# Edge pass of a graph attention kernel: destination rows brought once per node tile, edges and masks issued from ScalarE's queue

## The chip, the cores and the metric

The kernel runs on one core of a Trainium2 chip, as one program. The metric is the device time of one execution in microseconds; the median of three executions stands for a kernel. The profile is one further execution taken by the hardware profiler. PE is TensorE, DVE is VectorE, ACT is ScalarE, POOL is GpSimd, SP is SyncE, which only issues DMAs here.

## The reference

One graph transformer layer on 6250 nodes of 256 features with 100,000 edges sorted by destination. The part that the change touches is the edge attention:

```python
h = (x @ W.T).reshape(n, H, D)                      # H = 8 heads of D = 32
alpha = jnp.einsum('ehd,hd->eh', h[src], a_src) + jnp.einsum('ehd,hd->eh', h[dst], a_dst)
enc = jax.nn.relu(edge_attr @ edge_W.T + edge_b).reshape(-1, H, D)
alpha = alpha + jnp.sum(enc * h[dst], axis=-1)
alpha = jnp.where(alpha >= 0, alpha, 0.2 * alpha)
ex = jnp.exp(alpha - segment_max(alpha, dst)[dst])
attn = ex / jnp.maximum(segment_sum(ex, dst)[dst], 1e-10)
out = segment_sum(h[src] * attn[..., None], dst)
```

The layer adds a linear attention over all nodes and ends with a mixture of experts (eight, two a node). Those stages are not changed.

## The kernel before

Stages follow each other with a barrier between: edge tables, node rows, linear attention, the edge pass (`edge_pass`), then routing and experts. `node_rows` writes for every node tile of 128 nodes a row block `hd_parts`: the destination rows split into three bf16 parts of 264 columns, 198 KB a tile.

The edge pass walks over 440 pairs of visits. A visit is 128 edges whose destinations lie in one node tile; a pair (256 edge places, `EW`) belongs to one tile. Eight pairs make a batch (`PB`), so there are 55 batches (`NBATCH`); batches 3 to 53 run in a loop of 17 turns with three batches each. Since the edges are sorted, many pairs in a row share a node tile; there are 49 tiles (`NT`). Which tile a pair belongs to is packed in words of four (`nt_words`), read by `node_tiles` into registers.

The batch is pipelined over three ages. For batch n PE computes the edge encoding (`encode`, L820) and picks each edge's destination row with a one-hot matrix (`fetch`, L833); ACT applies the relu (`encoded`, L755); DVE multiplies both and sums per head (`multiply` L914, `reduce` L919). For batch n-1 the logits, segment maxima and exponentials are made. For batch n-2 DVE weighs the gathered source rows (`weigh`, L927), ACT makes one-hot rows of local destinations (`distances` L763, then `hot_rows` L770), PE sums into node rows (`collect`, L845), and DVE adds these to an accumulator (`accumulate`, L937). POOL gathers the source rows by indirect DMA (L731), three batches deep.

Each engine runs its own queue in the written order. A batch has four quarters q of two pairs. On ACT a quarter is: `encoded` of its first pair, two `distances`, `encoded` of its second pair, two `distances`, `hot_rows`. On PE it is: encode and fetch of the first pair, encode and fetch of the second, one small product, then `collect` of two pairs, which waits for the quarter's `hot_rows` and `weigh`. `encode` of a pair waits until `encoded` has emptied its one PSUM buffer.

SP's queue brings everything but the source rows, batch by batch: `bring_nodes` waits for the product that frees a slot (`hd_done`) and brings one tile per pair into `hd[p]`, four slots; `bring_edges` brings the edge attributes (`ea_t`) and the local destinations spread to all partitions (`loc_row`) for half a batch; the segment masks come once a batch. A wait of PE on `hd_in[p]` guards each fetch.

## Time and profile before

| | before |
|---|---|
| runs, us | 3001.26, 3004.57, 2993.13 (median 3001.26) |
| profiled execution, us | 2998.54 |
| its span, us | 2996.8 |
| PE busy, us (share) | 2154.9 (72%) |
| DVE busy | 1867.8 (62%) |
| ACT busy | 1167.7 (39%) |
| POOL busy | 1310.0 (44%) |
| hardware queue of SP | 233.71 MB, 26.2% of 16 engines |
| gathers' queue | 152.05 MB, 21.1% |
| mean granted TensorE clock | 0.908 of full speed |

The span is the time from the first to the last instruction; 1.7 us of the execution lie around it. The edge pass is the stretch from about 450 to 1765 us. Busy shares over the whole span mix stages with different limits, so for the change only rows of that stretch count. Idle time is given with what ended it: an engine's line that released it, a DMA, or "issue" where nothing in the profile did.

### The profile page before, as it was taken

Reading aid. Unit: us, or ns where it says so; the run is one execution under the profiler, and the core shown is the slowest. Engines: PE = TensorE matmul, PEld = TensorE weight load, DVE = VectorE, ACT = ScalarE, POOL = GpSimd, SP = SyncE. Lnnn points to the kernel's source line nnn. Section 1 sums busy time; section 2 is a strip of 40 time slices with the busy share of each in tenths; the row PEclk is TensorE's granted clock in tenths of the full one; section 3 lists DMA queues with packets and bytes.
Section 4 is the critical chain, followed back from the end, with each engine's and each line's share of the span. In section 5 each row is a group of like instructions: output and inputs, shape, how many; then the busy total and the mean of one; then the engine's idle time right before and its main releaser. Section 6 shows DMA issues by size and latency. Waiting matters only on the chain. (4 is left out here: it accounts for less than half of the span.)

```text
span 2996.8 us, 53986 instructions
## 1 busy us (share of the span) xinstructions
PE 2154.9 (72%) x10731; PEld 1557.1 (52%) x10732; DVE 1867.8 (62%) x4136; ACT 1167.7 (39%) x3064; POOL 1310.0 (44%) x1307
## 2 busy tenths in 40 slices
PE   0394605777777777777777764424999999999996
PEld 0263404555555555555555544423666666666664
DVE  4678488989898899898998896410333223333221
ACT  0263533555555555454545551122333333333221
POOL 3021007777777777777777751174111111111111
PEclk9997957999999999999999995566999999999998
DMA  7237227766666666666666644273122221122223
GB/s 179 79 140 191 80 86 212 197 185 196 191 194 189 192 194 193 193 191 195 192 194 191 195 128 129 91 257 144 30 32 32 32 32 31 31 32 32 32 32 105
DMA packets 259035, 393.19 MB, mean 131 GB/s; under 512 B 44366, under 2 KB 207289, under 8 KB 258679
## 3 DMA queue, kind: packets, MB, share of 16 engines
q1 hardware_dynamic: 189803, 233.71, 26.2%
q0 software_dynamic: 62768, 152.05, 21.1%
q10 hardware_dynamic: 6348, 6.40, 0.7%
q14 instruction: 106, 0.87, 0.1%
q8 instruction: 10, 0.16, 0.0%
HBM read 315.93 MB, written 82.50 MB: 133 GB/s over the span
## 5 line engine op out<-in xcount | busy, mean ns | idle before, releaser
L731 POOL DMA_INDIRECT rows<-h_rows,row_idx x880 | 956.8, 1087 | 310.9 <-issue 264.9
L845 PE MATMUL ps_sum<-weighted,onehot_f 128*128 128x264 f32 x1760 | 493.6, 428 | 327.9 <-ACT onehot_f L770 251.9
L845 PEld LDWEIGHTS ps_sum<-weighted,onehot_f 128*128 128x128 f32 x1760 | 341.0, 204 | 416.6 <-DVE acc L937 249.1
L755 ACT ACTIVATE enc<-ps_enc 128x512 f32<-128x512 f32 x440 | 261.7, 595 | 637.5 <-PE ps_enc L820 620.1
L1754 POOL DMA_INDIRECT node_out<-e_out,node_row x105 | 162.8, 1551 | 743.1 <-ACT e_out L1839 735.5
L833 PE MATMUL ps_hd<-hd,onehot 128*128 128x264 bf16 x2640 | 379.1, 281 | 24.2 <-DVE prod L914 12.2
L1804 PE MATMUL e_ps_y<-w_t,hidden_t 128*128 x1680 | 390.7, 385 | 0.8 <-ACT hidden_t L1849 0.8
L1786 PE MATMUL e_ps_h<-w_t,e_rows_t 128*128 x840 | 380.7, 596 | 0.4 <-ACT e_rows_t L1831 0.4
L1908 DVE TENSOR_SCALAR hidden_t<-e_ps_ht,b_cols 128x128 f32<-128x128 f32 x420 | 118.3, 345 | 354.0 <-PE e_ps_ht L1795 354.0
L1804 PEld LDWEIGHTS e_ps_y<-w_t,hidden_t 128*128 128x128 f32 x1680 | 310.5, 190 | 51.4 <-issue 1.0
L914 DVE TENSOR_TENSOR prod<-enc,ps_hd 128x528 f32<-128x528 f32 x440 | 307.1, 699 | 38.1 <-PE ps_hd L833 32.9
L927 DVE TENSOR_TENSOR weighted<-rows,ex 128x1056 f32<-128x1056 f32 x220 | 275.0, 1250 | 55.3 <-issue 55.2
L833 PEld LDWEIGHTS ps_hd<-hd,onehot 128*128 128x128 bf16 x2640 | 261.7, 100 | 73.6 <-issue 22.1
L763 ACT ACTIVATE away<-iota_row,local_col 128x128 f32<-128x128 f32 x880 | 299.7, 391 | 0.2
L919 DVE TENSOR_REDUCE alpha<-prod 128x32 f32<-128x1056 f32 x220 | 273.9, 1245 | 0.1
L1839 ACT ACTIVATE e_out<-e_ps_y,row_weight 128x256 f32<-128x256 f32 x105 | 49.8, 475 | 527.6 <-PE e_ps_y L1804 527.6
L820 PE MATMUL ps_enc<-enc_w,ea_t 128*128 128x256 bf16 x880 | 176.8, 284 | 89.5 <-DMA ea_t<-ea_part_rows 86.5
L1903 DVE COPY hidden<-e_ps_h 128x512 f32<-128x512 f32 x105 | 72.6, 692 | 261.5 <-PE e_ps_h L1786 261.5
L1786 PEld LDWEIGHTS e_ps_h<-w_t,e_rows_t 128*128 128x128 f32 x840 | 152.3, 191 | 153.4 <-issue 153.1
L937 DVE TENSOR_TENSOR acc<-acc,ps_sum 128x264 f32 x440 | 186.2, 423 | 4.6 <-DVE acc L937 2.5
L820 PEld LDWEIGHTS ps_enc<-enc_w,ea_t 128*128 128x128 bf16 x880 | 73.7, 101 | 184.2 <-DMA ea_t<-ea_part_rows 87.2
L770 ACT ACTIVATE onehot_f<-away 128x512 f32<-128x512 f32 x220 | 138.5, 630 | 19.1 <-PE ps_sum L845 0.5
(350 smaller groups left out, 2591.0 us busy)
## 6 DMA issues: line engine op xcount, KB each, us to landing
hd<-hd_part_rows SPq DMA_DIRECT2D x440, 198.0 KB
loc_row<-local_rows SPq DMA_DIRECT2D x110, 256.0 KB
w_in<-in_W SPq DMA_DIRECT2D x16, 1024.0 KB
rows<-h_rows,row_idx POOLq DMA_INDIRECT x880
list_rows<-zero_rows SPq DMA_DIRECT2D x53, 260.0 KB, 7.2
e_rows<-list_rows SPq DMA_DIRECT2D x106, 130.0 KB
hd_part_rows<-h_parts SPq DMA_DIRECT2D x49, 198.0 KB, 2.1
h_rows<-h_row SPq DMA_DIRECT2D x49, 136.0 KB, 1.7
```

The costliest lines, as they stand in the source:

```text
L731: pool.indirect_dma_start(rows[s][:, v, :], None, k.h_rows[:, :], bass.IndirectOffsetOnAxis(ap=src_idx[s][:, v:v + 1], axis=0)).then_inc(r ...
L755: nc.scalar.activation(enc[:, p % 2].rearrange("p v (h d) -> p v h d", d=HW)[:, :, :, 0:D], ps_enc[:, :, :].rearrange("p v (h d) -> p v h ...
L763: nc.scalar.activation(away[:, v, :], k.iota_row[:, :], ACT.Abs, scale=-1.0, bias=k.local_col[:, bass.ds(n * VB + (4 * q + v), 1)]).then_i ...
L820: last = nc.tensor.matmul(ps_enc[:, v, :], ea_t[half][:, c:c + P], k.enc_w[:, :], start=True, stop=True)
L833: last = nc.tensor.matmul(ps_hd[:, 2 * (p % 2) + v, 0:ROW], onehot[half][:, c:c + P], hd[p % 4][:, i * ROW:(i + 1) * ROW], start=i == 0, s ...
L845: last = nc.tensor.matmul(ps_sum[p % 2][:, 0:ROW], onehot_f[:, b, :], weighted[:, b, :], start=v == 0, stop=v == 1)
L914: nc.vector.tensor_tensor(prod[:, b:b + 2, :], enc[:, p % 2], ps_hd[:, 2 * (p % 2):2 * (p % 2) + 2, 0:ROW], ALU.mult).then_inc(prod_done, 1)
L919: nc.vector.tensor_reduce(alpha[:, s, 4 * q:4 * q + 4, :].rearrange("p v h -> p (v h)"), heads(prod[:, b:b + 4, :].rearrange("p v c -> p ( ...
L927: nc.vector.tensor_tensor(weighted[:, b:b + 4, :].rearrange("p v (h d) -> p v h d", d=HW), rows[s][:, 4 * q:4 * q + 4, 0:ROW].rearrange("p ...
L937: nc.vector.tensor_tensor(k.acc[:, at, :], k.acc[:, at, :], ps_sum[p % 2][:, 0:ROW], ALU.add).then_inc(added, 1)
L1786: last = nc.tensor.matmul(ps_h[n][:, :], rows_t[s][:, a * P:(a + 1) * P], k.w1_t[:, bass.ds(e * 4 + (2 * a + n), 1), :], start=a == 0, sto ...
L1804: last = nc.tensor.matmul(ps_y[:, 0:C], hidden_t[:, m, :], k.w2_t[:, bass.ds(e * 4 + m // 2, 1), (m % 2) * C:(m % 2 + 1) * C], start=False ...
```

## The change

A table `pairs_upto` is added in the edge tables: for each node tile, how many pairs lie in tiles up to it. DVE counts with five small operations, PE sums over partitions in one matmul, and the result is kept as integers in one row.

SP now brings only `hd_parts`, once per node tile, into a ring of four slots (`hd` with a slot dimension). Before it fills a slot again it loads `pairs_upto` of the tile that held the slot and waits until so many products are done. One semaphore, `hd_in`, counts tiles.

PE loads the tile word at each half batch, waits for `hd_in` of the pair's tile, and takes the slot `tile & 3` from a register.

ACT issues the edges and masks: `bring_edges` behind `encoded` of the first pair in quarters 0 and 2, `bring_masks` likewise in quarter 1, each behind a wait on `hd_done` or `shifted_ready`.

```diff
             nc.vector.tensor_copy(nt_i[:, :], nt_f[:, :]).then_inc(et_ready, 1)
-
+            link(nc.vector.tensor_scalar(upto_f[:, :], k.iota_row[:, 0:NT], nt_f[:, 0:1], None, ALU.is_ge))
+            for c in range(1, WC - 1):
+                link(nc.vector.scalar_tensor_tensor(upto_f[:, :], k.iota_row[:, 0:NT], nt_f[:, c:c + 1], upto_f[:, :], ALU.is_ge, ALU.add))
+            nc.vector.scalar_tensor_tensor(upto_b[:, :], k.iota_row[:, 0:NT], nt_f[:, WC - 1:WC], upto_f[:, :], ALU.is_ge, ALU.add).then_inc(upto_ready, 1)
+
+            dve.wait_ge(upto_met, 1)
+            link(nc.vector.tensor_copy(k.pairs_upto[:, :], ps_et[0:1, P:P + NT]))
...
+            pe.wait_ge(upto_ready, 1)
+            nc.tensor.matmul(ps_et[0:1, P:P + NT], ones_b[:, :], upto_b[:, :], start=True, stop=True).then_inc(upto_met, 1)
...
-        hd = [sb(f"hd{r}", [P, 3 * ROW], BF16) for r in range(4)]
+        hd = sb("hd", [P, 4, 3 * ROW], BF16)
...
-            def bring_edges(n, half):
-                pairs = bass.ds(n * PB + 4 * half, 4)
-                sp.dma_start(ea_t[half][0:27, :], k.ea_parts[:, pairs, :].rearrange("r w e -> r (w e)").unsqueeze(0)
-                             .to_broadcast([3, 9, HALF])).then_inc(ea_in[half], 16)
-                sp.dma_start(loc_row[half][:, :], k.local_rows[pairs, :].rearrange("(a w) e -> a (w e)", a=1)
-                             .to_broadcast([P, HALF])).then_inc(loc_in[half], 16)
-
-            def bring_nodes(n, half):
-                tiles = node_tiles(sp, k, n, half)
-                for p in range(4):
-                    sp.wait_ge(hd_done, n * PB + (4 * half + p + 1))
+            def bring_tile(t, r):
+                sp.dma_start(hd[:, r, :], k.hd_parts[bass.ds(t * P, P), :]).then_inc(hd_in, 16)
+                sp.wait_ge(hd_in, t * 16 + 16)
+                sp.sem_inc(sp_seen, 1)
+
+            for t in range(4):
+                bring_tile(t, t)
+            with sp.Fori(1, NT // 4) as it:
+                for r in range(4):
+                    t = it * 4 + r
+                    upto = sp.value_load(k.pairs_upto[0:1, bass.ds(t - 4, 1)], min_val=0, max_val=WPAD)
+                    sp.wait_ge(hd_done, upto + 4)
                     sp.sem_inc(sp_seen, 1)
-                    sp.dma_start(hd[p][:, :], k.hd_parts[bass.ds(tiles[p] * P, P), :]).then_inc(hd_in[p], 16)
-
-            def batch(n, s, last):
-                bring_nodes(n, 0)
-                bring_edges(n, 1)
-                sp.wait_ge(shifted_ready, n + 1)
-                sp.sem_inc(sp_seen, 1)
-                sp.dma_start(masks[s][:, 0:3 * P], k.mask_rows[bass.ds(n * VB, VB), :].unsqueeze(1).to_broadcast([VB, H, 3 * P])).then_inc(masks_in[s], 16)
-                bring_nodes(n, 1)
-                if not last:
-                    bring_edges(n + 1, 0)
-
-            sp.wait_ge(set_up, 3)
-            bring_edges(0, 0)
-            with sp.Fori(0, TURNS + 1) as it:
-                for s in range(3):
-                    batch(it * 3 + s, s, False)
-            batch(NBATCH - 1, 0, True)
+                    bring_tile(t, r)
+            upto = sp.value_load(k.pairs_upto[0:1, NT - 5:NT - 4], min_val=0, max_val=WPAD)
+            sp.wait_ge(hd_done, upto + 4)
+            sp.sem_inc(sp_seen, 1)
+            bring_tile(NT - 1, 0)
...
+            def bring_edges(n, half):
+                pairs = bass.ds(n * PB + 4 * half, 4)
+                act.wait_ge(hd_done, n * PB + 4 * half if not isinstance(n, int) or n > 0 else 4)
+                act.sem_inc(act_seen, 1)
+                act.dma_start(ea_t[half][0:27, :], k.ea_parts[:, pairs, :].rearrange("r w e -> r (w e)").unsqueeze(0)
+                              .to_broadcast([3, 9, HALF])).then_inc(ea_in[half], 16)
+                act.dma_start(loc_row[half][:, :], k.local_rows[pairs, :].rearrange("(a w) e -> a (w e)", a=1)
+                              .to_broadcast([P, HALF])).then_inc(loc_in[half], 16)
+
+            def bring_masks(n, s):
+                act.wait_ge(shifted_ready, n + 1)
+                act.sem_inc(act_seen, 1)
+                act.dma_start(masks[s][:, 0:3 * P], k.mask_rows[bass.ds(n * VB, VB), :].unsqueeze(1).to_broadcast([VB, H, 3 * P])).then_inc(masks_in[s], 16)
...
                         if new:
                             encoded(n, 2 * q + pair)
+                        if new and q == 0 and pair == 0:
+                            bring_edges(n, 1)
+                        if new and q == 1 and pair == 0:
+                            bring_masks(n, j)
+                        if new and q == 2 and pair == 0 and not (isinstance(n, int) and n == NBATCH - 1):
+                            bring_edges(n + 1, 0)
...
+            act.wait_ge(set_up, 3)
+            bring_edges(0, 0)
...
-            def fetch(n, p):
+            def fetch(n, p, tile):
                 half = p // 4
                 w = n * PB + p
                 if p % 4 == 0:
                     pe.wait_ge(onehot_ready, n * 2 + (half + 1))
-                pe.wait_ge(hd_in[p % 4], n * 32 + (16 * half + 16))
+                pe.wait_ge(hd_in, tile * 16 + 16)
                 pe.wait_ge(prod_done, w + 1)
                 for v in range(2):
                     c = (p % 4) * EW + v * P
                     for i in range(3):
                         last = nc.tensor.matmul(ps_hd[:, 2 * (p % 2) + v, 0:ROW], onehot[half][:, c:c + P],
-                                                hd[p % 4][:, i * ROW:(i + 1) * ROW], start=i == 0, stop=i == 2)
+                                                hd[:, bass.ds(tile & 3, 1), i * ROW:(i + 1) * ROW], start=i == 0, stop=i == 2)
...
                         if new:
+                            if p % 4 == 0:
+                                tiles = node_tiles(pe, k, n, p // 4)
                             encode(n, p, j)
-                            fetch(n, p)
+                            fetch(n, p, tiles[p % 4])
```

On ACT's queue, in quarter 0 of the loop's first batch, these instructions follow each other before the change (L755 is `encoded`, L763 `distances`; ISA and REGISTER_ALU are register steps):

```order
L755 ACTIVATE enc<-ps_enc 128x16x32
L762 ISA
L763 ISA
L763 ACTIVATE away<-iota_row,local_col 128x128
L763 ISA
L763 ACTIVATE away<-iota_row,local_col 128x128
```

And after it, where L769 is `encoded`, L755 and L757 are `bring_edges`, L777 `distances`:

```order
L769 ACTIVATE enc<-ps_enc 128x16x32
L753 REGISTER_ALU
L755 ISA
L755 DMA ea_t<-ea_part_rows 27x1x1024
L757 DMA loc_row<-local_rows 128x1024
L776 ISA
L777 ISA
L777 ACTIVATE away<-iota_row,local_col 128x128
L777 ISA
L777 ACTIVATE away<-iota_row,local_col 128x128
```

Two DMAs with their register steps now stand between the first `encoded` and the first `distances` of the quarter.

On PE's queue, where a half batch begins after a `collect` (L845; L820 is `encode`, L833 `fetch`), before the change:

```order
L845 MATMUL ps_sum<-weighted,onehot_f 128x264 x2
L817 REGISTER_ALU
L820 MATMUL ps_enc<-enc_w,ea_t 128x256 x2
L827 REGISTER_ALU
L828 REGISTER_ALU
L833 MATMUL ps_hd<-hd,onehot 128x264 x6
```

And after it (L842 is `encode`, L850 the wait on the tile's arrival, L855 `fetch`, L111 the load of the tile word):

```order
L111 ISA
L111 TENSOR_LOAD nt_words
L839 REGISTER_ALU
L842 MATMUL ps_enc<-enc_w,ea_t 128x256 x2
L849 REGISTER_ALU
L850 REGISTER_ALU
L850 ISA
L855 REGISTER_ALU
L855 ISA
L855 MATMUL ps_hd<-hd,onehot 128x264
L855 ISA
L855 MATMUL ps_hd<-hd,onehot 128x264
```

A register load comes ahead of the encode, and register steps stand between encode and fetch and among the first products of the fetch.

## Rows read from the trace of the kernel before

**Rows 1.** Busy of PE, PEld, DVE, ACT, POOL, PEclk, DMA; gathers: busy, idle.
```profile
500.00:1700.00 1200.00, 887.45 (x5226) 673.62 (x5226) 1079.41 (x1957) 618.30 (x1605) 888.33 (x853) 0.96 0.69 192
...
L731 POOL DMA_INDIRECT rows<-h_rows,row_idx x803 | 877.1, 1092 | 284.4 <-issue 241.8 <-POOL row_idx L724 42.5
```

**Rows 2.** Waits, 500 to 1700 us: total us, times, longest us.
```profile
ACT enc L755 <- PE ps_enc L820: 560.6, 209, 7.1
PEld ps_sum L845 <- DVE acc L937: 244.3, 137, 4.2
...
PE ps_sum L845 <- ACT onehot_f L770: 237.2, 175, 1.8
...
DVE weighted L927 <- issue: 55.0, 16, 3.9
...
DVE prod L914 <- PE ps_hd L833: 27.8, 31, 1.8
```

**Rows 3.** Waits of SyncE's queue, same stretch.
```profile
SPq L695 <- PE ps_hd L833: 611.0, 398, 8.9
```

**Rows 4.** Timeline of PE: start us, us, instruction [idle before <-releaser].
```profile
1008.89 2.05 PE L845 MATMUL ps_sum<-weighted,onehot_f 128*128 128x264 f32 x8 [1.14 <-ACT onehot_f L770]
...
1014.16 2.05 PE L845 MATMUL ps_sum<-weighted,onehot_f 128*128 128x264 f32 x8 [1.11 <-ACT onehot_f L770]
...
1020.02 2.05 PE L845 MATMUL ps_sum<-weighted,onehot_f 128*128 128x264 f32 x8 [1.55 <-ACT onehot_f L770]
...
1028.01 3.48 PE L845 MATMUL ps_sum<-weighted,onehot_f 128*128 128x264 f32 x8 [3.62 <-DVE acc L937]
```

**Rows 5.** Timeline of ACT, one quarter.
```profile
1037.16 0.60 ACT L755 ACTIVATE enc<-ps_enc 128x512 f32<-128x512 f32 x1 [2.43 <-PE ps_enc L820]
1037.66 0.68 ACT L763 ACTIVATE away<-iota_row,local_col 128x128 f32<-128x128 f32 x2
1038.24 0.60 ACT L755 ACTIVATE enc<-ps_enc 128x512 f32<-128x512 f32 x1
...
1039.54 0.63 ACT L770 ACTIVATE onehot_f<-away 128x512 f32<-128x512 f32 x1
1042.59 0.60 ACT L755 ACTIVATE enc<-ps_enc 128x512 f32<-128x512 f32 x1 [2.42 <-PE ps_enc L820]
```

**Rows 6.** Timeline of DVE, two L927 of quarter 0.
```profile
1025.74 1.26 DVE L927 TENSOR_TENSOR weighted<-rows,ex 128x1056 f32<-128x1056 f32 x1 [3.44 <-issue]
...
1047.88 1.25 DVE L927 TENSOR_TENSOR weighted<-rows,ex 128x1056 f32<-128x1056 f32 x1
```

**Rows 7.** Timeline of PE, another batch.
```profile
635.00 3.71 PE L845 MATMUL ps_sum<-weighted,onehot_f 128*128 128x264 f32 x8 [1.71 <-ACT onehot_f L770]
```

**Rows 8.** Busy time as in rows 1, around the slow collect.
```profile
1028.00:1031.50 3.50, 3.49 (x10) 2.71 (x11) 3.17 (x7) 0.00 (x0) 2.77 (x3) 0.58 0.46 121
```

**Rows 9.** DMA queues and issues, 500 to 1700 us.
```profile
q1 hardware_dynamic: 82473, 118.18, 33.7%
...
hd<-hd_part_rows SPq DMA_DIRECT2D x402, 198.0 KB
```

**Rows 10.** Timeline of the first edges, SyncE issue and DVE use.
```profile
451.23 0.40 SPq L688 DMA_DIRECT2D loc_row<-local_rows  x1
...
454.82 0.49 DVE L905 TENSOR_SCALAR onehot<-loc_row,iota_col 128x1024 bf16<-128x1024 bf16 x1 [7.08 <-DMA loc_row<-local_rows]
```

**Rows 11.** Instructions of L1734 on PE: ns min/median/max.
```profile
L1734 PEldq TENSOR_LOAD <-expert_row x210: 294/300/493, 2079.3 to 2960.8; - x105
```

**Rows 12.** Timeline of SyncE around a half batch.
```profile
1038.18 6.87 SPq L696 DMA_DIRECT2D hd<-hd_part_rows  x4
1045.24 0.83 SPq L686 DMA_DIRECT2D ea_t<-ea_part_rows  x1
1046.19 0.34 SPq L688 DMA_DIRECT2D loc_row<-local_rows  x1
1046.89 0.63 SPq L703 DMA_DIRECT2D visit_masks<-mask_rows  x1
```

More of the change, by code:

```diff
@@ L177, in edge_tables @@
         ps_et = ps("ps_et", [P, 512])
+        upto_f = sb("pairs_upto_f", [P, NT])
+        upto_b = sb("pairs_upto_b", [P, NT], BF16)
+        upto_ready, upto_met = sem("upto_ready"), sem("upto_met")
         ps_local = ps("ps_local", [P, 2, 512])
@@ L666, in edge_pass @@
         loc_in = [sem(f"loc_in{s}") for s in range(2)]
-        hd_in = [sem(f"hd_in{r}") for r in range(4)]
+        hd_in = sem("hd_in")
         masks_in = [sem(f"masks_in{s}") for s in range(3)]
         rows_in = [sem(f"rows_in{s}") for s in range(3)]
+        act_seen = sem("p_act_seen")
         set_up, idx_ready, pool_seen, sp_seen = sem("set_up"), sem("idx_ready"), sem("p_pool_seen"), sem("p_sp_seen")
@@ L1955, in program @@
         k.enc_w = sb("enc_w", [P, C], BF16)
+        k.pairs_upto = sb("pairs_upto", [1, NT], I32)
         k.nt_words = sb("nt_words", [1, WPAD // 4], I32)
```

## The prediction

> **What bounds the kernel now.** I read the page's groups first, then the waits of the steady edge pass, then the timelines of single batches. The edge pass runs from about 450 to 1765 us. I take 500 to 1700 us as its steady part: 50 batches in 1200 us, 24.0 us each, three to a turn of the loop.
>
> In that stretch DVE is the fullest engine, 1079.4 us of 1200. GpSimd is nearly as full: its 803 gathers are busy 877.1 us and it idles 241.8 us between them with no releaser [rows 1]. ACT looks spare: it waits 560.6 us for PE before the activation of L755. PE in turn waits for ACT's one-hot rows (237.2 us) and its weight loads for DVE's additions (244.3 us) [rows 2]. So three engines hand work round in a ring, and idle time alone does not say who sets its pace. No wait of PE or DVE in this stretch names a DMA [rows 2]. SyncE's queue sits idle 611.0 us waiting for the products of L833 [rows 3].
>
> The ring of one quarter is read in a timeline. PE starts `collect` (L845) at 1008.89, 1014.16 and 1020.02 us: 5.27 and 5.86 us apart (the longer quarter is the one with the exponents), each after a wait for ACT's one-hot rows [rows 4]. On ACT the quarter is: the activation of L755 starts when PE's encode ends (1037.16), two distances start at 1037.66, the second encode activation at 1038.24, two more distances behind it, the one-hot rows run 1039.54 to 1040.17, and the next L755 starts at 1042.59 after 2.42 us of waiting [rows 5]. Between the first L755 and the one-hot rows ACT is never idle. PE's collect (2.05 us) and its next encode fill the rest. A batch of this ring is 3 x 5.27 + 5.86 = 21.7 us. DVE's own queue needs 1047.88 - 1025.74 = 22.1 us from one L927 of quarter 0 to the next [rows 6]. So ring and DVE tie within 0.5 us.
>
> The rest of 24.0 is two things. Once per turn of the loop DVE sits idle about 3.4 us before L927 with no releaser (55.0 us in 16 times [rows 2]; one is 3.44 us [rows 6]): 1.1 us a batch. And some collects run at half the granted clock: 3.48 us after an idle of 3.62, 3.71 after 1.71, against 2.05 [rows 4, 7]; the granted clock is 0.58 of full speed over 1028.0 to 1031.5, most of it the lower of its two levels, 1.2 against 2.4 GHz [rows 8]. Of the 201 collects of the timeline all 15 after 2.8 us of idle or more were slow, 14 of the 52 after 1.5 to 2.2 us, and one of the 134 after 1.3 us or less; rows 4 and 7 show one of each. That is 30 x 1.4 / 50 = 0.8 us a batch. 22.1 + 1.1 + 0.8 = 24.0.
>
> **The change part by part.**
>
> *Destination parts once per node tile.* 440 transfers become 49; 402 of 198 KB stand in the steady part [rows 9]. Of the hardware queue's 118.18 MB there, 79.6 MB go, two thirds of its 33.7% share [rows 9]; the gathers' traffic stays. Nothing waits for these transfers now, so I take 0 gain; at best all of DVE's waits for L833 go, 27.8 us [rows 2], and at worst nothing is gained. The ring of four is ahead by far: 440 pairs over 49 tiles are 9 pairs a tile, 27 us at 3 us a pair, against 3.6 us from issue to use of a 256 KB transfer [rows 10]. Even a tile of 4 pairs gives 12 us.
>
> *PE takes the tile word and a slot from a register.* Each half batch adds one register load, each fetch six to seven register steps. A register load takes 0.30 us on PE in a later stage [rows 11]. PE's waits name other engines [rows 2], so its queue runs ahead of it. The load and the steps stand behind collect (2.05 us) and between matmuls of 1.06 us a pair. Cost 0; if the queue's lead is gone, 0.3 us for each of two loads a batch, 0.6 x 54 = 32 us.
>
> *Set-up.* Five small DVE operations, one matmul and one copy lie ahead of the wait for the gathered rows: below 2 us, hidden by the gathers, taken as 0.
>
> *ACT brings edges and masks.* This is the term that counts. In quarters 0 and 2 two DMAs, in quarter 1 one, stand between the first L755 and the distances, where ACT is never idle. On SyncE the issue of `ea_t` holds the queue 0.83 us, `loc_row` 0.34 us, the masks 0.63 us [rows 12]. From the end of the previous issue (1038.18 + 6.87 = 1045.05) to the end of the `loc_row` issue (1046.53) is 1.48 us with the register steps between, and from there to the end of the masks' issue (1047.52) 0.99 us [rows 12]. ACT's queue then still has the distances' own register steps and waits; SyncE's gap for such steps is 0.36 us (1046.53 to 1046.89). What covers it is L755 itself: the first distance starts 0.50 us after it (1037.16 to 1037.66) [rows 5]. So edges delay the distances by 1.48 + 0.35 - 0.50 = 1.3 us, masks, whose 0.99 us hold one such gap already, by 0.99 + 0.2 - 0.50 = 0.7 us. The new waits on `hd_done` and `shifted_ready` are met by then (products of a batch or more ago), and behind them in ACT's queue stand the distances and the one-hot rows for which PE waits. Per batch 2 x 1.3 + 0.7 = 3.3 us, all on the ring: 21.7 + 3.3 = 25.0 us. Lower bound 0 (the issue costs ACT's arithmetic nothing), upper bound the issue with no cover, 2 x 1.8 + 1.2 = 4.8.
>
> The Trainium skill, "DMA: Bandwidth & Descriptors", section "Issuing engines are not separate DMA queues", says that spreading issues only saves the sequencer's time, which is usually small relative to the transfer. By that rule the cost would be near the lower bound. "Perfetto Trace Analysis", section "DMA Instruction — HWDGE (DVE, Sync)", says that the issuing sequencer is free for its next instruction only when the issue's slice ends; by it the whole slice counts, as in my sum. The trace shows the slices and the gaps [rows 12], not one between two activations.
>
> *What this does to the other two terms.* With a ring of 25.0 us DVE (22.1) has 2.9 us to spare a batch, so its idle of 3.4 us at the loop's head is mostly absorbed: I keep 0.2 of the 1.1 us. PE's idle before collect grows from 1.11 to 1.14 us to about 2.5 us in quarters 0 and 2 and 1.8 us in quarter 1. Rows exist for 1.5 to 2.2 us (one in four slow) and for 2.8 us and more (all slow) [rows 4, 7]; 2.5 us lies between, and I take half there and one in four in the other two quarters: 2 x 0.5 + 2 x 0.25 = 1.5 slow collects a batch at 1.35 us: 2.0 us. Bounds: one in four throughout, 4 x 0.25 x 1.35 = 1.4, and every one at 2.5 us, (2 + 0.5) x 1.45 = 3.6.
>
> Sum: 25.0 + 0.2 + 2.0 = 27.2 us against 24.0, +3.2 us a batch, for 54 batches with these DMAs +173 us. The profiled execution took 2998.5 us (span 2996.8): 3171 us. The median of the runs shown, 3001.3, lies 2.8 above it: **3174 us**.
>
> **Rivals.**
>
> *A. Fewer transfers win (faster).* If ACT's issues fall into its 2.4 us waits for PE, nothing is paid, and with 79.6 MB less in the queues PE and DVE get their operands sooner. For it: 560.6 us of waiting on ACT. Against it: that waiting lies ahead of L755, the issues behind it, where ACT has no gap. The most it gives are DVE's waits for L833, 27.8 us of 1200, or 31 us in the whole pass: 2970 us. It decides as soon as the first distance still starts within 0.6 us of L755.
>
> *B. Hidden, no change.* The issues delay the distances by 0.5 us or less a batch and the ring stays tied with DVE: 0 to 0.4 us a batch, about 3000 to 3020 us. For it: DVE at 22.1 gives 0.4 us of slack. Against it: the slices of rows 12.
>
> *C. The clock falls in nearly every quarter.* The wait of 2.5 us is long enough each time; the clock term is 3.6 us: 25.0 + 0.2 + 3.6 = 28.8, +259 us: 3260 us. For it: all idles above 2.8 us did it. Against: of the idles up to 2.2 us three in four did not.
>
> *D. ACT's loop gets too long.* DVE's loop body, 312 instructions in the program's order, idles 3.4 us at each head; ACT's of 208 never does [rows 2]. ACT's grows to 235. If it crosses into DVE's behaviour, ACT idles 3.4 to 4.2 us a turn, of which its 2.4 us wait for PE hides a part: up to 2 us x 18 = 36 us more, 3210 us. "Runtime: NRT & Kernel Launch", section "Instruction fetch mechanics", says that a taken branch outside a two-page window stops for a fetch; the trace agrees for DVE, 3.4 us a turn.
>
> *E. The ring of tiles makes PE wait* (a tile late, each 3 us, 45 times: +135 us). The 12 us of lead speak against it.
>
> **How the numbers follow.** Forecast 3174: chance 0.58, its own range 3080 to 3240. C 0.11, D 0.09, E 0.02, A 0.12, B 0.08. A measurement of this kernel tells about 0.5% (15 us) from no change. Slower by more than that: forecast, C, D, E, and none of A: 0.80. Within: most of B and a little of A: 0.08. Faster: 0.12. The range for 8 in 10 leaves out A, part of B and the end of C: 3020 to 3265 us. Its lower end is the issue at a quarter of its cost with the clock as before: a ring of 21.7 + 0.8 = 22.5, with 1.1 and 0.8 as before 24.4 us, +0.4 x 54: 3023.
>
> **What would show it.** Right: between L755 and the first distance in quarters 0 and 2 a stretch of about 1.8 us with two DMA issues on ACT's queue; ACT's wait for PE before L755 stays 2.2 to 2.4 us a quarter; PE's 237.2 us of waits for L770 [rows 2] grow to above 400 us; DVE idles 3 us or more a batch waiting for L833 or L755, with its "issue" idle still there but in its slack; batches 26.5 to 28 us apart; granted clock below 0.93; hardware-queue share down to about 12 points. Wrong: distances right behind L755; PE waiting for `hd`; an idle of ACT with no releaser once per turn (D); PE's queue holding back encode (L842) behind the register load; or the clock unchanged at idles of 2.5 us, as before, which alone would bring the sum to 25.0 + 0.2 + 0.8 = 26.0, 3109.

## The result, and the profile after

The changed kernel takes 3178.9 us (median; 3177.5 to 3179.7), the kernel before 3001.5 us on the same chip: a ratio of 1.060, 95% interval 1.058 to 1.061. The forecast was 3174 us. The profiled execution of the kernel after took 3179.7 us (span 3177.9), that of before 2998.5. All times here are of fast executions; one of busy_act (3806.7 us) and one of late_early (4546.2 us) ran in a slower state and are left out.

All of it is in the edge pass. The forward scan on DVE runs once a batch, 55 times. Its row in each of four kernels gives the first and last start (instruction, ns min/median/max, first to last start in us). First the kernel before:

```profile
L956 DVE TENSOR_TENSOR_SCAN fwd<-visit_masks,ps_misc x55: 406/415/419, 488.3 to 1765.9; 128x128 f32<-128x128 bf16 x55
```

and the kernel after:

```profile
L980 DVE TENSOR_TENSOR_SCAN fwd<-visit_masks,ps_misc x55: 407/412/415, 488.3 to 1944.7; 128x128 f32<-128x128 bf16 x55
```

The first scan starts at the same time, so the new set-up steps cost nothing. The 54 steps between first and last take 23.66 us each before and 26.97 us after: 3.31 x 54 = 179 us, which is nearly all of the 181 us between the two spans.

The steady part of the pass after, in the columns of [rows 1], then its waits (total us, times, longest us), which answer to [rows 2] and [rows 3]:

```profile
500.00:1700.00 1200.00, 866.78 (x4585) 612.01 (x4583) 961.57 (x1716) 554.06 (x1409) 769.75 (x747) 0.91 0.41 115
```

```profile
ACT enc L769 <- PE ps_enc L842: 503.9, 176, 4.7
PE ps_sum L867 <- ACT onehot_f L784: 264.5, 155, 2.2
PEld ps_sum L867 <- DVE acc L961: 223.3, 119, 2.5
...
POOL row_idx L724 <- DVE weighted L951: 181.4, 43, 6.4
DVE prod L938 <- ACT enc L769: 101.6, 116, 1.3
PEld ps_sum L867 <- ACT onehot_f L784: 98.3, 56, 2.1
ACT away L777 <- issue: 89.3, 101, 1.2
PEld ps_hd L855 <- issue: 83.0, 184, 0.5
DVE prod L938 <- PE ps_hd L855: 72.8, 84, 2.2
...
ACT away L777 <- PE ps_hd L855: 34.4, 30, 1.2
DVE weighted L951 <- issue: 34.1, 13, 2.9
...
SPq L708 <- PE ps_hd L855: 1082.1, 35, 172.8
```

Only 44 batches fit into the 1200 us that held 50, so no engine is near its limit: DVE is busy 962 us where it was 1079, GpSimd 770 where it was 888. What is new is a wait of ACT ahead of its distances (`away`, L777), 89.3 + 34.4 us in 131 times, in three of four quarters. Behind it stand new waits of DVE for the products' two operands, 101.6 and 72.8 us, together 4.0 us a batch, and of GpSimd for DVE, 181 us, 27.5 before. Nothing waits for a tile of destination parts. SyncE itself waits 1082 us until a tile may be overwritten. The clock column is 0.91 where it was 0.96.

ACT's timeline, the first two quarters of a batch (start us, us, instruction [idle before <-releaser]), to be laid beside [rows 5]:

```profile
1014.84 0.60 ACT L769 ACTIVATE enc<-ps_enc 128x512 f32<-128x512 f32 x1 [2.20 <-PE ps_enc L842]
1015.12 0.78 ACTq L755 DMA_DIRECT2D ea_t<-ea_part_rows  x1
1016.01 0.37 ACTq L757 DMA_DIRECT2D loc_row<-local_rows  x1
1016.61 0.70 ACT L777 ACTIVATE away<-iota_row,local_col 128x128 f32<-128x128 f32 x2 [1.17 <-PE ps_hd L855]
1017.21 0.57 ACT L769 ACTIVATE enc<-ps_enc 128x512 f32<-128x512 f32 x1
1017.69 0.68 ACT L777 ACTIVATE away<-iota_row,local_col 128x128 f32<-128x128 f32 x2
1018.49 0.63 ACT L784 ACTIVATE onehot_f<-away 128x512 f32<-128x512 f32 x1
1021.56 0.60 ACT L769 ACTIVATE enc<-ps_enc 128x512 f32<-128x512 f32 x1 [2.43 <-PE ps_enc L842]
1021.86 0.62 ACTq L763 DMA_DIRECT2D visit_masks<-mask_rows  x1
1022.69 0.69 ACT L777 ACTIVATE away<-iota_row,local_col 128x128 f32<-128x128 f32 x2 [0.53 <-issue]
```

From the encoded rows to the first distance it is 1.77 us with two issues between and 1.13 us with one, where it was 0.50: 1.27 and 0.63 us more. The hot rows follow 3.65 us behind the encoded rows, where [rows 5] have 2.38, and ACT's wait for PE ahead of the next quarter is as long as ever (2.43). So the delay goes round the ring in full: 2 x 1.27 + 0.63 = 3.17 us a batch. (The row that puts 1.17 us down to PE is the same idle. The products of L855 that it names were done by 1011.1, ahead of PE's collect at 1012.54, and the rows between show what ACT's queue was doing.)

PE's collects, which answer to [rows 4] and [rows 7]:

```profile
1012.54 2.05 PE L867 MATMUL ps_sum<-weighted,onehot_f 128*128 128x264 f32 x8 [1.16 <-ACT onehot_f L784]
1019.26 2.04 PE L867 MATMUL ps_sum<-weighted,onehot_f 128*128 128x264 f32 x8 [2.18 <-ACT onehot_f L784]
1025.32 3.70 PE L867 MATMUL ps_sum<-weighted,onehot_f 128*128 128x264 f32 x8 [1.51 <-ACT onehot_f L784]
1033.67 2.04 PE L867 MATMUL ps_sum<-weighted,onehot_f 128*128 128x264 f32 x8 [2.11 <-ACT onehot_f L784]
1039.76 2.04 PE L867 MATMUL ps_sum<-weighted,onehot_f 128*128 128x264 f32 x8 [1.36 <-ACT onehot_f L784]
```

The quarters at full clock are 6.72, 6.06 and 6.09 us long, and 8.35 us the one that holds the slow collect of 3.70. Without what that collect took over 2.05 it is 6.70, and the ring of a batch is 6.72 + 6.06 + 6.70 + 6.09 = 25.6 us. Of the 176 collects in the steady part 51 were slow (over 2.3 us) and together they took 84 us more than 2.05 us each: 1.9 us a batch. Before it was 43 us in 201 collects, 0.85 us a batch.

The transfers did what the change says (queue, packets, MB, share of 16 engines, in the steady part). SyncE's queue, 118.18 MB and 33.7% in [rows 9], is now two:

```profile
q10 hardware_dynamic: 21491, 31.99, 8.7%
q1 hardware_dynamic: 5040, 7.10, 2.0%
```

39 MB in place of 118, and in fewer batches. The gathers took 1083 ns each where [rows 1] have 1092: with two thirds of the other traffic gone they ran 0.8% faster.

### The profile page after: what moved, and what is told of

Read it like the earlier page. It is cut to its first block and busy times, and to the rows that moved or that the text cites. A ratio compares the mean times of both kernels' runs of the same rounds, so it can differ in the third digit from the quotient of the medians.

```text
span 3177.9 us, 54464 instructions
## 1 busy us (share of the span) xinstructions
PE 2264.3 (71%) x10732; PEld 1583.3 (50%) x10733; DVE 1885.3 (59%) x4141; ACT 1179.9 (37%) x3064; POOL 1301.1 (41%) x1307
## 5 line engine op out<-in xcount | busy, mean ns | idle before, releaser
L867 PE MATMUL ps_sum<-weighted,onehot_f 128*128 128x264 f32 x1760 | 552.1, 467 | 363.4 <-ACT onehot_f L784 318.1
L867 PEld LDWEIGHTS ps_sum<-weighted,onehot_f 128*128 128x128 f32 x1760 | 380.0, 227 | 467.1 <-DVE acc L961 261.5
L769 ACT ACTIVATE enc<-ps_enc 128x512 f32<-128x512 f32 x440 | 258.3, 587 | 656.7 <-PE ps_enc L842 639.4
L855 PE MATMUL ps_hd<-hd,onehot 128*128 x2640 | 398.4, 288 | 60.1 <-issue 38.3
L777 ACT ACTIVATE away<-iota_row,local_col 128x128 f32<-128x128 f32 x880 | 301.4, 391 | 147.2 <-issue 106.0
L855 PEld LDWEIGHTS ps_hd<-hd,onehot 128*128 128x128 bf16 x2640 | 246.6, 101 | 176.7 <-issue 123.1
L842 PE MATMUL ps_enc<-enc_w,ea_t 128*128 128x256 bf16 x880 | 181.4, 290 | 88.9 <-DMA ea_t<-ea_part_rows 86.5
L842 PEld LDWEIGHTS ps_enc<-enc_w,ea_t 128*128 128x128 bf16 x880 | 76.9, 105 | 184.0 <-DMA ea_t<-ea_part_rows 86.9
```

Of the source, the lines that this page charges most:

```text
L769: nc.scalar.activation(enc[:, p % 2].rearrange("p v (h d) -> p v h d", d=HW)[:, :, :, 0:D], ps_enc[:, :, :].rearrange("p v (h d) -> p v h ...
L777: nc.scalar.activation(away[:, v, :], k.iota_row[:, :], ACT.Abs, scale=-1.0, bias=k.local_col[:, bass.ds(n * VB + (4 * q + v), 1)]).then_i ...
L842: last = nc.tensor.matmul(ps_enc[:, v, :], ea_t[half][:, c:c + P], k.enc_w[:, :], start=True, stop=True)
L855: last = nc.tensor.matmul(ps_hd[:, 2 * (p % 2) + v, 0:ROW], onehot[half][:, c:c + P], hd[:, bass.ds(tile & 3, 1), i * ROW:(i + 1) * ROW], ...
L867: last = nc.tensor.matmul(ps_sum[p % 2][:, 0:ROW], onehot_f[:, b, :], weighted[:, b, :], start=v == 0, stop=v == 1)
```

## The experiments

The theory, from here on *issue*: what ACT spends issuing transfers stands between its encoded rows and its hot rows, on the ring that sets the pace, and PE's longer waits bring more collects at the lower clock. Rivals: *steps* (PE's register load and slot arithmetic), *traffic* (the ring of tiles, the changed transfers), *queue* (something particular to transfers issued by ACT). Ratios are to the kernel before on the same chip, with 95% intervals.

| kernel | us | ratio |
|---|---|---|
| after | 3178.9 | 1.060 (1.058 to 1.061) |
| edges_on_act | 3177.0 | 1.058 (1.055 to 1.062) |
| pe_slots | 3008.4 | 1.003 (1.001 to 1.005) |
| masks_on_act | 3024.2 | 1.008 (1.005 to 1.010) |
| late_issue | 3014.3 | 1.005 (1.003 to 1.006) |
| busy_act | 3205.8 | 1.065 (1.062 to 1.069) |
| pe_filler | 3108.2 | 1.035 (1.033 to 1.038) |
| after_early | 2997.0 | 0.998 (0.996 to 1.000) |
| late_early | 2999.7 | 0.999 (0.998 to 1.001) |
| dist_early | 2989.2 | 0.996 (0.995 to 0.998) |
| dist_logits | 2977.2 | 0.991 (0.989 to 0.993) |
| dist_row_act | 2964.7 | 0.987 (0.985 to 0.989) |
| after_row_act | 2978.2 | 0.992 (0.990 to 0.995) |

**One half of the change: edges and masks moved to ACT, nothing else** (edges_on_act).

```diff
# the kernel before; SyncE keeps bring_nodes alone
                         if new:
                             encoded(n, 2 * q + pair)
+                        if new and q == 0 and pair == 0:
+                            bring_edges(n, 1)
+                        if new and q == 1 and pair == 0:
+                            bring_masks(n, j)
+                        if new and q == 2 and pair == 0 and ...:
+                            bring_edges(n + 1, 0)
```

> The kernel before, with the edges and masks issued by ACT at the places where the kernel after has them, destination parts still brought once per pair by SP, no table, no slots. Theory issue: the whole loss is in this half, so 3150 to 3185 (3001.5 + 54 x 3.15 + the clock's share). Rival steps or traffic: 3005 to 3080, the rest of the loss being in the half left out.

3177.0 us. This half alone brings a loss as large as the whole change does. The destination parts brought once per tile, with all that belongs to them, add 2 us by the medians (3178.9 against 3177.0), which is less than the two intervals can tell apart.

**The other half's cost on PE: slots from a register, alone** (pe_slots).

```diff
                             if p % 4 == 0:
+                                word = pe.value_load(k.nt_words[0:1, bass.ds(n * 2 + p // 4, 1)])
                             encode(n, p, j)
-                            fetch(n, p)
+                            fetch(n, p, (word >> 24) + p % 4)
...
-                            hd[p % 4][:, i * ROW:(i + 1) * ROW]
+                            hd[:, bass.ds(slot & 3, 1), i * ROW:(i + 1) * ROW]
```

> The kernel before, in which PE works out the slot of the destination parts from a register (one load of a table word and per pair two register additions and three address instructions), everything else as before. Theory issue: 3000 to 3010, these steps lie in PE's wait. Rival steps: 54 x 2 us or more, 3100 and up.

3008.4 us, 8 us above before: within what issue expects and far from steps. The prediction had priced these steps at 0. They aren't quite free. The trace of this kernel has 42 more register steps a batch than the kernel before, that of the kernel after 54 more (it also works out each pair's tile and the wait for it), so the 8 us are for some four fifths of them. The waits of this kernel, steady part:

```profile
PE ps_sum L845 <- ACT onehot_f L770: 166.9, 143, 1.6
...
PEld ps_hd L833 <- issue: 72.0, 197, 1.0
```

PE's weight loads for the products now wait 72.0 us for PE's own queue (9.2 before), and the wait for hot rows is smaller by about as much: 167 us, where [rows 2] have 237. The steps use up time in which PE would have waited.

**A smaller dose: the masks alone** (masks_on_act). The diff is the two `bring_masks` lines of edges_on_act.

> The kernel before, with only the masks issued by ACT (one of the five issues of a batch, 0.63 us ahead of the distances of the second quarter). Theory issue, with cost in proportion to the delay: 54 x 0.63 = 34 us, and with the clock's share as measured after the change (1.9 - 0.8 us a batch for 3.15 us of delay, so 0.22 per batch here) 46: 3030 to 3055. If DVE's 22.1 us a batch hides part of it (the ring has about 0.4 us a batch of room, or what DVE is late at the loop's head absorbs it): 3001 to 3030.

3024.2 us, 24 us above before on the same chip: 0.45 us a batch for an issue that delays the distances by 0.63. It lies in the second of the ranges that I gave. The full dose, 3.17 us, costs 3.31 a batch, which in proportion would be 0.66 for 0.63. So the small dose is partly hidden, as two nearly tied limits (ring and DVE) let one expect. That DVE hides it isn't shown by itself, and two doses don't give the shape between them.

**The same transfers, issued one step later** (late_issue).

```diff
# the kernel after
                         if new:
                             encoded(n, 2 * q + pair)
-                        if new and q == 0 and pair == 0:
-                            bring_edges(n, 1)
...
                     if old:
                         hot_rows(n - 2, q)
+                    if new and q == 0:
+                        bring_edges(n, 1)
...
```

> The kernel after, with ACT's three pieces of transfer work (two edge blocks and the masks) issued behind the hot rows of their quarter in place of ahead of the first distances. Theory issue (what ACT spends issuing stands between the encoded rows and the hot rows for which PE's collects wait, 3.15 us a batch, and the lower clock follows from it): behind the hot rows ACT has 1.8 to 2.4 us of waiting to hide 1.3 us in, so the time falls back to 2995 to 3030. Rival steps (PE's register steps and the slot that it works out cost the time): 3160 to 3180, as before this edit. Rival traffic (the ring of tiles or the changed transfers): also about 3179.

3014.3 us, 14 us above before on the same chip. Of the 177 us, 163 are gone by moving three calls behind the hot rows. ACT's timeline in this kernel:

```profile
1002.44 0.60 ACT L769 ACTIVATE enc<-ps_enc 128x512 f32<-128x512 f32 x1 [3.96 <-PE ps_enc L842]
1002.93 0.68 ACT L777 ACTIVATE away<-iota_row,local_col 128x128 f32<-128x128 f32 x2
...
1004.73 0.63 ACT L784 ACTIVATE onehot_f<-away 128x512 f32<-128x512 f32 x1
1005.01 0.77 ACTq L755 DMA_DIRECT2D ea_t<-ea_part_rows  x1
1005.88 0.38 ACTq L757 DMA_DIRECT2D loc_row<-local_rows  x1
1007.71 0.60 ACT L769 ACTIVATE enc<-ps_enc 128x512 f32<-128x512 f32 x1 [2.35 <-PE ps_enc L842]
```

The issues cost what they did, 0.77 and 0.38 us, but lie in the 2.35 us in which ACT waits for PE; encoded to hot rows is 2.29 us, and the quarter 5.27 us as in [rows 4]. Steps and traffic are the same as in the kernel after, so neither explains the 163 us. The 14 us that are left weren't separated. PE's register steps are among them, and so is a wait that the kernel before hasn't: `loc_row`, issued later now, arrives late for DVE 26 times in the 1200 us, 14.1 us in total.

**The same time on ACT without a transfer** (busy_act).

```diff
# the kernel before
+                        if new and pair == 0 and q in (0, 2):
+                            spend(2, 1)      # two activations of 128x512, one of 128x128
+                        if new and pair == 0 and q == 1:
+                            spend(1, 0)
```

> The kernel before, with no transfer moved; at the places where the kernel after issues them ACT computes something that nobody reads: two activations of 128x512 and one of 128x128 behind the first encoded rows of the first and third quarter (0.5 + 0.5 + 0.3 us), one of 128x512 in the second (0.5 us), together about 3.1 us a batch. Theory order (any work of that length at that place on ACT costs this, whether transfer or arithmetic): 3150 to 3190, as after. Rival queue (the loss is particular to issuing transfers from ACT: their landing, their descriptors, the DMA queue): 3001 to 3080.

3205.8 us: above the range that I gave, and the loss is there with no transfer moved at all. ACT's timeline:

```profile
1004.67 0.60 ACT L762 ACTIVATE enc<-ps_enc 128x512 f32<-128x512 f32 x1 [2.36 <-PE ps_enc L831]
1005.17 1.14 ACT L754 ACTIVATE spent<-iota_row 128x512 f32<-128x512 f32 x2
1006.21 0.30 ACT L756 ACTIVATE spent<-iota_row 128x128 f32<-128x128 f32 x1
1006.41 0.68 ACT L770 ACTIVATE away<-iota_row,local_col 128x128 f32<-128x128 f32 x2
```

Encoded rows to distances: 1.74 us, much as with two issues (1.77). What counts is the place and the time, not the transfer, and queue falls. That it cost 27 us more than the kernel after is explained in part: its slow collects took 98 us of the steady part (43 batches), 2.3 us a batch against 1.9, which is some 20 of the 27 us. The rest stayed open.

**The clock's share: matmuls in PE's wait** (pe_filler). They write to the bank that the collect is about to overwrite.

```diff
# the kernel after
                     if old:
+                        pe.wait_ge(added, (n - 2) * PB + (2 * q + 1))
+                        for f in range(4 if q in (0, 2) else 2):
+                            nc.tensor.matmul(ps_sum[0][:, 0:192], k.ident[:, :], ...)
                         collect(n - 2, 2 * q)
```

> The kernel after, with matmuls of 192 columns that nobody reads put into PE's wait ahead of its collects: four in the first and third quarter (about 1.5 us at full clock in a wait of 2.0 to 2.2 us), two in the others (0.75 us in 1.2 to 1.5 us). Theory clock (of the 178 us, 54 x 1.1 = 59 us are collects at half clock that PE's longer waits bring, and the 43 us of before come from the same): the collects run at 2.05 us again and the time falls by 60 to 100 us, to 3080 to 3120. Rival (the slow collects don't depend on what PE does ahead of them): 3175 to 3200.

3108.2 us: 71 us less, though PE does more. Two collects with the fillers ahead of them:

```profile
1015.86 1.55 PE L912 MATMUL ps_sum<-iota_row,ident 128*128 128x192 f32 x8
1018.09 2.05 PE L867 MATMUL ps_sum<-weighted,onehot_f 128*128 128x264 f32 x8 [0.68 <-ACT onehot_f L784]
...
1022.94 0.92 PE L912 MATMUL ps_sum<-iota_row,ident 128*128 128x192 f32 x4 [0.30 <-DVE acc L964]
1024.07 2.05 PE L867 MATMUL ps_sum<-weighted,onehot_f 128*128 128x264 f32 x8 [0.22 <-ACT onehot_f L784]
```

The idle ahead of these collects is 0.2 to 0.7 us. Of the 185 collects in the steady part 12 were slow, where it was 51 of 176. All 12 stand behind 1.9 to 2.7 us of idle ahead of their fillers, about once a turn; of the 170 with less than 1.4 us there none was slow. The granted clock of the steady part is 0.98 where it was 0.91. So what PE does ahead of a collect sets its clock. The slow collects fell from 1.9 to 0.2 us a batch, 92 us in 54 batches, and 71 of these came out as time; what the fillers themselves cost wasn't measured. What is left above the kernel before is 108 us, 2.0 a batch, or 2.6 with the slow collects taken off both (0.85 and 0.2 us): below the 3.17 of the issues, and the difference stays open.

**The ring made shorter: ACT's distances first.** They need nothing of the encoded rows and can be computed in ACT's wait for PE.

```diff
                 for q in range(4):
+                    if old:
+                        distances(n - 2, q, 0)
+                        distances(n - 2, q, 1)
                     for pair in range(2):
                         if new:
                             encoded(n, 2 * q + pair)
...
-                        if old:
-                            distances(n - 2, q, pair)
```

On the kernel before (dist_early):

> The kernel before, with ACT's four distance steps of a quarter put ahead of its first encoded rows, where ACT waits 2.2 to 2.4 us for PE. Theory ring: the way from encoded rows to hot rows (2.38 us) loses some 1.1 us a quarter, the ring falls from 21.7 to about 17.5 us a batch and DVE's 22.1 us with its 1.1 us at the loop's head bound alone; PE waits less before its collects, so they run at half clock less often: 23.2 to 23.6 us a batch in place of 24.0, 2955 to 2985. Rival DVE alone (the ring has no share in the 24.0 us of the kernel before): 2995 to 3005.

2989.2 us: 11 us faster, less than the 15 to 45 that I expected, more than DVE alone. Its DVE waits in the steady part:

```profile
DVE weighted L928 <- issue: 59.1, 16, 4.1
DVE acc L944 <- DVE acc L938: 20.8, 50, 0.7
DVE prod L915 <- PE ps_hd L834: 13.9, 23, 0.9
```

With 1092.1 us of work these are nearly the whole 1200: DVE is the limit. Why the gain fell short of the range is open in part, but one step of the expectation failed: PE's collects were to run at half clock less often, and 28 of 203 were slow, 45 us, where it was 30 of 201 and 43 us. PE no longer waits for the hot rows (28.6 us) but for DVE's additions (227.1 us, up to 4.3 us each).

On the kernel after, with the transfers issued where they are in it (after_early):

> The kernel after, its transfers issued where they are in it (behind the first encoded rows), but the four distance steps of the quarter ahead of these rows. Theory two limits (a batch costs the longer of the ring and DVE's 22.1 us, plus what the loop's head and the half clock add): the ring of 25.0 us loses about 1.1 us a quarter, to some 20.6, and is shorter than DVE's work again, so the issues cost nothing though they stand in the same place: 2990 to 3015. Rival toll (3.15 us of ACT a batch cost 3 us wherever the ring stands): 3179 less the 11 us that the early distances gave to the kernel before, 3160 to 3175.

2997.0 us. This is the sharpest test: the issues are the same, in the same place ahead of the hot rows, and the 182 us are gone once the ring has room. ACT's timeline:

```profile
1003.54 0.60 ACT L769 ACTIVATE enc<-ps_enc 128x512 f32<-128x512 f32 x1 [2.60 <-PE ps_enc L843]
1003.83 0.78 ACTq L755 DMA_DIRECT2D ea_t<-ea_part_rows  x1
1004.71 0.37 ACTq L757 DMA_DIRECT2D loc_row<-local_rows  x1
1005.27 0.60 ACT L769 ACTIVATE enc<-ps_enc 128x512 f32<-128x512 f32 x1 [1.13 <-PE ps_enc L843]
1005.76 0.62 ACT L784 ACTIVATE onehot_f<-away 128x512 f32<-128x512 f32 x1
1006.52 1.28 ACT L777 ACTIVATE away<-iota_row,local_col 128x128 f32<-128x128 f32 x4
```

Encoded rows to hot rows is 2.22 us with both issues in it, less than the 2.38 of [rows 5] without them. Toll falls.

With both moves, distances first and transfers behind the hot rows (late_early):

> The kernel after with both moves: the transfers issued behind the hot rows, and the distances ahead of the first encoded rows. In the first and third quarter ACT then has 1.3 us of issuing and 1.3 us of distances in a wait that was 2.2 us. Theory order: 0.1 to 0.4 us of it comes out in those quarters, far less than the 1.3 us of the kernel after, so 2965 to 3000. Rival traffic or steps: above 3014, which the late issue alone gave.

2999.7 us, the upper end of what I gave: once the ring is shorter than DVE's work it makes no difference where the issues stand (2997.0 or 2999.7).

**The limit that is left: DVE.** The fade is DVE's scaling of the sums already kept for a node tile when a higher maximum comes. On dist_early, the logits ahead of the fade (dist_logits), then also the row selection on ACT (dist_row_act).

```diff
# DVE, quarter 0
+                    if met and q == 0:
+                        logits(n - 1, s1, ...)
                     if q == 0 and old:
                         fade_first(n - 2, tiles[0])
...
-                    if met and q == 0:
-                        logits(n - 1, s1, ...)
# PE, turn_logits
+                pe.wait_ge(faded, m + 1)
# dist_row_act: on ACT behind the last hot rows, in place of DVE's is_equal
+                nc.scalar.activation(row_away, k.iota_row, ACT.Abs, scale=-1.0, bias=k.first_at[...])
+                nc.scalar.activation(row_sel, row_away, ACT.Relu, scale=-1.0, bias=1.0)
```

> The kernel before with the early distances, and on DVE the logits of a batch ahead of the fade of the first rows, which waits 0.41 us for the sum just ahead of it (20.8 us in 51 batches). Theory two limits (DVE is the limit there): the wait is filled, 54 x 0.41 = 22 us, so 2965 to 2980. Rival ring (a chain over PE still sets the quarter): no change, 2985 to 2992.

> As the kernel with early distances and early logits, and the row selection (128x128, 0.311 us on DVE, once a batch) computed by ACT behind its last hot rows in two activations. Theory two limits: another 54 x 0.311 = 17 us less, 2948 to 2965. Rival: ACT's 0.5 us more delay the copy of the exponentials for which DVE waits, and nothing is won or up to 15 us lost against the kernel without it.

2977.2 and 2964.7 us, steps of 12 and 12.5 where 22 and 17 were expected (the first is 15 when each kernel is laid beside before on its own chip): right in kind, about two thirds in size. A part of what is missing is a new wait: the logits, now earlier, wait 20.6 us in the steady part of dist_logits for the gathered rows, where dist_early has 0.8. dist_row_act is the fastest kernel here, 1.3% (1.1 to 1.6) ahead of the kernel before. DVE's waits in it:

```profile
DVE weighted L938 <- issue: 63.4, 16, 4.3
DVE alpha L959 <- DMA rows<-h_rows,row_idx: 8.5, 8, 1.3
DVE prod L925 <- PE ps_hd L842: 7.1, 14, 1.0
```

The wait for the fade is gone; the idle at the loop's head, 4.0 us a turn, is what remains.

**The change itself on the best kernel** (after_row_act): the three edits above on the kernel after.

> The kernel after with all three edits of the best kernel so far (early distances, logits ahead of the fade, row selection on ACT); against that kernel (2964.7) it differs only in the measured change itself: tiles brought once, PE's register steps, edges and masks issued by ACT. Theory two limits (DVE is the limit in both, transfers and issues are hidden, PE's steps cost some 8 us): 2965 to 2978. Rival traffic (a third of the transferred bytes less frees DVE, the gathers or the ends of DMAs): 2930 to 2958. Rival ACT: with row selection, distances and issues ACT's quarter is full again and the ring shows: above 2985.

2978.2 us, 13.5 us above dist_row_act, at the upper end of two limits and far from traffic, which expected it below. PE's steps in pe_slots measured 8 us, DVE now waits 21.3 us for PE's products where it waited 7.1, and 18.3 us for the gathered rows where it waited 8.5. How the 13.5 us divide among PE's steps, the issues and these waits wasn't measured. With the main cost gone, bringing a tile once in place of nine times still wins nothing that shows: no engine had waited for those transfers.

## Why the prediction came out as it did

The time (3174 for 3178.9) and the mechanism held, but not every step. That the time is within 5 us is partly luck: a batch was to cost 21.7 + 3.3 + 0.2 + 2.0 = 27.2 us and cost 22.2 + 3.2 + 0 + 1.9 = 27.3, with one term short and three too large.

- **The issue delay**, the main term: 3.3 us a batch predicted, 3.17 measured, 1.27 and 0.63 for 1.3 and 0.7. That SyncE's slices would carry over to ACT held (0.78, 0.37 and 0.62 us for 0.83, 0.34 and 0.63 in [rows 12]). The new waits on `hd_done` were met, as said, but by the products of the quarter just before, not of a batch ago: `bring_edges` waits for the fourth or eighth pair, whose products stand ahead of the collect and the encode for which ACT has waited. busy_act, late_issue and after_early show that it counts because of where the ring stood. The Trainium skill, "DMA: Bandwidth & Descriptors", section "Issuing engines are not separate DMA queues", calls the sequencer's time usually small relative to the transfer; here it was 177 us in one place and at most 14 in another, with the same transfers. The Trainium skill, "Perfetto Trace Analysis", section "DMA Instruction — HWDGE (DVE, Sync)", says that the issuing sequencer is free when the slice ends; the trace agrees: ACT's next instruction starts 0.23 us behind the slice of `loc_row`.
- **The ring's length before**: 21.7 us was read off one batch of three. My own [rows 5] have a quarter of 5.43 us (1037.16 to 1042.59) beside the 5.27 of [rows 4]; in two of the loop's three batches it is 5.43, and 6.0 to 6.1 with the exponents, a ring of 22.4, so 22.2 in the mean. The term was 0.5 us short.
- **The idle at the loop's head**: 0.2 us of it kept; by the sum nothing is left that adds. The ring of 22.2 + 3.2 and the clock's 1.9 make 27.3, which is what 44 batches in 1200 us are. DVE still idles there (34.1 us, 13 times), in its slack.
- **The clock**: 2.0 us a batch predicted, 1.9 measured, by another way than I took. I had PE idle 2.5 us ahead of the collects of quarters 0 and 2 and every second one slow. It idled 1.9 to 2.4 us in 85 of 176 cases, and 35 of these were slow; nine of 65 behind 1.4 us or less were slow too, where before it was one of 134. The idle was shorter, and PE's register steps are the likely reason, as they fill a part of it: in edges_on_act, without them, 59 of 176 idles were over 2.4 us, in the kernel after one. So the step "every second at 2.5 us, one in four else" had the wrong idle, and too many collects at half clock: 1.5 a batch, where 51 in 44 batches are 1.2. But each of these takes 1.65 us more (84 us for 51), not 1.35, and the two errors cancelled: that 2.0 came near 1.9 was luck. pe_filler shows that the term itself is real.
- **PE's steps at 0**: four fifths of them cost 8 us by themselves (bound given: 32), none that can be seen in the kernel after, where edges_on_act without them is as slow.
- **PE's wait for the one-hot rows**, predicted to grow from 237.2 to above 400 us: it grew to 264.5, from 4.7 to 6.0 us a batch. That step missed because PE's register steps, priced at 0, use up a part of the wait (32.0 and 83.0 us of "issue" ahead of L855): in edges_on_act, which has the same delay and not these steps, the row is 370.3 us. The window also holds 44 batches where it held 50.
- **The other signs**: ACT's 2.2 to 2.4 us for PE stayed, DVE waits 4.0 us a batch for its operands, the hardware queues carry 10.7 points, 27.3 us a batch, all as said. The sign "clock below 0.93" was badly put: the kernel before has 0.908 over its whole span. In the steady part it fell from 0.96 to 0.91.
- **The rivals.** A is out: after_row_act, with the ring shortened, was slower than dist_row_act, and the gathers ran at 1083 ns for 1092. B fell with the rows of ACT. C: 51 of 176 collects were slow, not nearly all of them. D: one idle of 4.1 us on ACT with no releaser in 15 turns; the loop of 235 rows didn't stall as DVE's does. What DVE's idle at the loop's head is, a fetch of instructions or something else, no run here shows. E: no wait of PE for a tile in the steady part.

## What to carry to other kernels

An engine's total idle says nothing about where it has room: ACT waited 560 us of 1200, all of it ahead of the encoded rows, and 3 us a batch put behind them cost 3.3. Before an engine is given transfers to issue, find in its timeline the instruction ahead of which it waits and put them there, or first take other work off the ring (after_early: two calls moved, 182 us). Transfers that nobody waited for were worth nothing when removed, though they were two thirds of the queue's bytes. And a wait of PE that grows is dearer than its length, since the matmuls behind it may run at the lower clock.

## What the runs showed of the hardware that I had not expected

- An issue on ACT's queue overlaps the activation ahead of it, but not the one behind it: it starts 0.28 us after the start of the encoded rows (1015.12 against 1014.84), while these run 0.60 us, and the next activation starts only behind the last issue, 0.23 us later. Without an issue the next activation starts 0.50 us after the encoded rows.
- Matmuls that nobody reads made a kernel 2.2% faster (3178.9 to 3108.2): the granted clock of the edge pass rose from 0.91 to 0.98 of 2.4 GHz.
- Address arithmetic on PE's queue (three address steps and two register steps a pair) shows as 72 us of "issue" ahead of L833 in pe_slots, where the kernel before has 9.2, and costs 8 us; the wait for the hot rows behind it fell from 237 to 167 us.
- DVE's idle at the head of its loop is the largest wait left to it, 63.4 us of 1200 in the fastest kernel, up to 4.3 us a turn. I didn't try to remove it.
